# The hidden rows of a mixture-of-experts stage transposed by the DMA instead of TensorE and VectorE

## The chip, the cores and the metric

One core of a Trainium2 chip runs the whole kernel. The metric is the device time of one execution in microseconds (us). The engines are named TensorE (PE in the profile, with its weight loads as PEld), VectorE (DVE), ScalarE (ACT), GpSimd (POOL) and SyncE (SP). SP and POOL also issue DMAs; a name with a q behind it (SPq) is that engine's sequencer.

## The reference

The input `x` has 4 x 1024 rows of 1024 values. First comes a cross attention whose result is added to `x`, then a layer norm and a feed-forward part with a shared expert and eight routed ones:

```
h = layernorm(x)                                   # 4096 rows of 1024
sel, w = the two best of 8 sigmoid(h @ gate) + bias
routed row r (8192 of them): u = w[r] * h[token(r)]
  hid = silu(u @ w1[e].T) * (u @ w3[e].T)          # 704 units, bf16
  y   = hid @ w2[e].T                              # 1024 values
out = x + shared(h) + sum of the two y of a token
```

`shared` has the same form with weights of its own, in float32.

## The kernel before

The kernel runs in stages that hardly overlap on TensorE: projections and attention, the shared expert's up products together with the routing, the routed stage, and the shared expert's down products with the gather of the routed results. The change lies in the routed stage alone.

The routed rows are sorted by expert and padded to 71 tiles of 128 rows (`ET`), of which each belongs to one expert. For a tile `t`:

- SP loads the rows from memory into `g` (`load_g`, L473 to L477), six tiles ahead of their use.
- TensorE transposes them, eight blocks of 128x128 (`gt_turn`, L1499), into PSUM; ScalarE copies them to `gt`.
- TensorE multiplies `gt` with the expert's up weights (`routed_up`, L1510): 8 blocks times 4 products, 704 columns for the silu in `ps_c` and 704 in `ps_a`, as two halves of 352 each.
- ScalarE makes the silu (L878), VectorE the product `rh`, 128 rows by 704 units in bf16, padded to 768 (`routed_product`, L1246).
- TensorE transposes `rh`, six blocks of 128x128 (`ht_turn`, L1537), into PSUM, and VectorE copies them to `ht` (`ht_out`, L1239).
- TensorE multiplies `ht` with the down weights (`routed_down`, L1523), 6 blocks times 2 products of 512 columns. ScalarE and VectorE move one half each to `y`, and SP stores `y` (`store_y`, L517).

Each engine has its own written order. TensorE's is, for each `t`: `gt_turn(t + 1)`, `routed_up(t)`, `routed_down(t - 1)`, `ht_turn(t)`. So a tile's down product comes after the next tile's up product. VectorE's is `ht_out(t - 1)`, `routed_product(t)`, `y_right(t - 1)`. SP's is `load_g(t + 6)`, `store_y(t - 1)`; at `t` = 3 it also issues six loads of 512 KB, at `t` = 30 two of 1.5 MB and two of 512 KB, for the stage behind. `rh`, `ht` and `y` have two buffers each.

POOL loads the experts' weights into two sets of buffers (L656 to L668). For an expert `e` from the third on it waits until the last up product of expert `e - 2` is done, issues the up weights in two DMAs of 1408 KB, waits for the last down product of `e - 2`, issues the down weights of 1536 KB, and then waits until both have landed before it looks at the next expert. TensorE waits for these landings before an expert's first products (`g_w`, raised on L666 and L668).

Of the kernel before, what the change touches and what calls it, by code (L numbers as in the profile page):

```python
# [10 lines left out]
BF16 = mybir.dt.bfloat16  # L11
# [5 lines left out]
P = 128  # L17
# [9 lines left out]
HC = -(-HID // P)  # L27
# [3 lines left out]
ET = TOPK * TOK // P + E - 1  # L31
# [18 lines left out]
def nth(n, ring):  # L50

    return 16 * (n // ring + 1)


class Sems:


    def __init__(self, ctx, nc):
        def one(name):
            return ctx.enter_context(nc.semaphore(name))  # L60

        def ring(name, n):
            return [one(f"{name}{i}") for i in range(n)]


        self.c_pool, self.c_gate = one("c_pool"), one("c_gate")
        self.d_w, self.d_bias, self.d_gate, self.d_idle = ring("d_w", 2), one("d_bias"), one("d_gate"), one("d_idle")
        self.a_w, self.v_w = one("a_w"), one("v_w")

        self.d_c = [ring(f"d_c{p}_", 2) for p in (0, 1)]  # L70
        self.a_ch, self.v_cl = one("a_ch"), one("v_cl")
        self.p_u, self.a_uh, self.v_ul = one("p_u"), one("a_uh"), one("v_ul")
        self.d_spill = ring("d_spill", 2)

        self.d_k, self.d_q = ring("d_k", 2), ring("d_q", 4)
        self.p_en, self.v_max, self.a_exp, self.v_inv, self.a_att = (
            one(n) for n in ("p_en", "v_max", "a_exp", "v_inv", "a_att"))
        self.p_att, self.a_atth, self.v_attl = one("p_att"), one("a_atth"), one("v_attl")
        self.d_xt, self.a_xh, self.v_xl = ring("d_xt", 2), one("a_xh"), one("v_xl")
        self.d_x, self.v_bn, self.v_mv, self.g_ve, self.g_r, self.v_nm, self.a_xp = (  # L80
            ring("d_x", 3), one("v_bn"), one("v_mv"), one("g_ve"), one("g_r"), one("v_nm"), one("a_xp"))
        self.p_mm, self.v_x1, self.d_x1 = one("p_mm"), one("v_x1"), ring("d_x1", 3)
        self.v_bn2, self.v_mv2, self.g_ve2, self.g_r2, self.v_x2 = (
            one(n) for n in ("v_bn2", "v_mv2", "g_ve2", "g_r2", "v_x2"))
        self.p_x2t, self.a_x2t, self.d_x2t = one("p_x2t"), one("a_x2t"), ring("d_x2t", 2)

        self.d_s1, self.a_s1, self.v_s1 = ring("d_s1_", 2), one("a_s1"), one("v_s1")
        self.d_s2, self.a_s2, self.v_s2 = ring("d_s2_", 3), one("a_s2"), one("v_s2")

        self.p_up, self.a_sh, self.v_hs, self.d_h = one("p_up"), one("a_sh"), one("v_hs"), ring("d_h", 3)  # L90

        self.p_gate, self.a_lg, self.p_lg, self.v_lg, self.a_sig = (
            one(n) for n in ("p_gate", "a_lg", "p_lg", "v_lg", "a_sig"))
        self.v_rt, self.v_routed, self.p_rk, self.v_de, self.v_dest = (
            one(n) for n in ("v_rt", "v_routed", "p_rk", "v_de", "v_dest"))
        self.d_xo, self.v_xo, self.a_dsp, self.d_dsp = ring("d_xo", 2), one("v_xo"), one("a_dsp"), ring("d_dsp", 2 * TOPK)

        self.p_cnt, self.v_plan, self.d_tail, self.v_slot = one("p_cnt"), one("v_plan"), one("d_tail"), one("v_slot")

        self.d_wup, self.d_wdn, self.g_w = ring("d_wup", 2), ring("d_wdn", 2), one("g_w")  # L100
        self.d_g = ring("d_g", GR)
        self.p_gt, self.a_gt, self.p_ru, self.a_sil, self.v_rh = (
            one(n) for n in ("p_gt", "a_gt", "p_ru", "a_sil", "v_rh"))
        self.p_ht, self.v_ht, self.p_dn, self.a_y, self.v_y, self.d_y = (
            one("p_ht"), one("v_ht"), one("p_dn"), one("a_y"), one("v_y"), ring("d_y", 2))
        self.c_pad, self.g_turn = one("c_pad"), one("g_turn")

        self.d_wd, self.a_wd, self.v_wd = one("d_wd"), one("a_wd"), one("v_wd")
        self.d_hb, self.a_hh, self.v_hl = ring("d_hb", 2), one("a_hh"), one("v_hl")
        self.d_xd, self.d_yd, self.v_s, self.p_dd, self.v_o, self.d_o = (  # L110
            ring("d_xd", 4), ring("d_yd", 3), one("v_s"), one("p_dd"), one("v_o"), ring("d_o", 4))
# [155 lines left out]
def build(nc, x, xt, ctxt, wqk, bqk, gate_w, ebias, w13, w2, sw13, sw2, out):  # L267
# [10 lines left out]
    with ExitStack() as ctx:  # L278
        s = Sems(ctx, nc)
        m = Mem(nc, ctx)  # L280
# [62 lines left out]
        def sync_program(eng):  # L343
# [148 lines left out]
            for b in range(NB):  # L492
                for p in range(ITEMS):
                    n = b * ITEMS + p
# [19 lines left out]
                                eng.dma_start(rows_d[bass.ds(row, P), :], m.zeros[:]).then_inc(s.d_tail, 16)  # L514


            def store_y(t):  # L517
                eng.wait_ge(s.a_y, t + 1)
                eng.wait_ge(s.v_y, t + 1)
                eng.dma_start(y_d[t * P:(t + 1) * P, :], m.y[t % 2][:]).then_inc(s.d_y[t % 2], 16)  # L520
# [3 lines left out]
            for t in range(ET):  # L524
                if t + GD < ET:
                    load_g(t + GD)
                if t >= 1:
                    store_y(t - 1)
                if t == 3:
                    for c in range(HC):  # L530
                        eng.dma_start(m.wd_raw[:, c], sw2[c]).then_inc(s.d_wd, 16)
                if t == 30:
                    eng.wait_ge(s.v_wd, HC + 1)
                    for b in (0, 1):
                        for k in range(3):
                            eng.wait_ge(s.d_h[k], stored(NB * ITEMS - 3 + k))
                        eng.dma_start(m.hb[b][:], h_d[b]).then_inc(s.d_hb[b], 16)
                    for n in (0, 1):
                        eng.dma_start(m.xd[n][:], x1_d[n]).then_inc(s.d_xd[n], 16)
            store_y(ET - 1)  # L540


# [374 lines left out]
        def vector_program(eng):  # L917
# [318 lines left out]
                        route(b + 1)  # L1236


            def ht_out(t):  # L1239
                eng.wait_ge(s.p_ht, t + 1)  # L1240
                if t >= 2:
                    eng.wait_ge(s.p_dn, t - 1)
                eng.tensor_copy(m.ht[t % 2][:].rearrange("p c n -> p (c n)"),
                                m.pd[:, 1].bitcast(BF16)[:, 0:HC * P]).then_inc(s.v_ht, 1)

            def routed_product(t):  # L1246
                if t >= 2:
                    eng.wait_ge(s.p_ht, t - 1)
                for i in (0, 1):
                    eng.wait_ge(s.a_sil, 2 * t + i + 1)  # L1250
                    eng.tensor_tensor(m.rh[t % 2][:, i * HALF:(i + 1) * HALF], m.sil[:, i * HALF:(i + 1) * HALF],  # L1251
                                      m.pa[:, i, 0:HALF], ALU.mult).then_inc(s.v_rh, 1)
# [26 lines left out]

            slot_steps = slots()  # L1280
            for t in range(ET):
                if t >= 1:
                    ht_out(t - 1)
                routed_product(t)
                if t >= 1:
                    y_right(t - 1)
                if 10 <= t < 10 + HC:
                    wd_low(t - 10)
                if 20 <= t < 20 + E + 2:
                    next(slot_steps)  # L1290
                if 60 <= t < 63:
                    hidden_low(t - 60)
            ht_out(ET - 1)
            y_right(ET - 1)


# [19 lines left out]
        def tensor_program(eng):  # L1316
# [206 lines left out]
            def routed_down(t):  # L1523
                expert = eng.value_load(m.table[0:1, 1, t:t + 1], min_val=0, max_val=E - 1)
                buf = expert & 1
                eng.wait_ge(s.g_w, expert * 2 + 2)
                eng.wait_ge(s.v_ht, t + 1)
                if t >= 1:
                    eng.wait_ge(s.a_y, t)
                    eng.wait_ge(s.v_y, t)  # L1530
                for c in range(HC):
                    for i in (0, 1):
                        ins = eng.matmul(m.pb[:, i], m.ht[t % 2][:, c, :],  # L1533
                                         m.we_d[:, buf, c, i * 512:(i + 1) * 512], start=c == 0, stop=c == HC - 1)
                ins.then_inc(s.p_dn, 1)

            def ht_turn(t):  # L1537
                eng.wait_ge(s.v_rh, 2 * (t + 1))
                if t >= 1:
                    eng.wait_ge(s.v_ht, t)  # L1540
                else:
                    eng.wait_ge(s.c_pad, 2)
                to = m.pd[:, 1].bitcast(BF16)
                for c in range(HC):
                    ins = eng.transpose(to[:, c * P:(c + 1) * P], m.rh[t % 2][:, c * P:(c + 1) * P], m.ident_b[:])  # L1545
                ins.then_inc(s.p_ht, 1)

            eng.wait_ge(s.v_plan, PLAN)
            eng.wait_ge(s.v_hs, NB * ITEMS - 1)
# [1 line left out]
            for t in range(ET):  # L1551
                if t + 1 < ET:
                    gt_turn(t + 1)
                routed_up(t)
                if t >= 1:
                    routed_down(t - 1)
                ht_turn(t)
            routed_down(ET - 1)


# [69 lines left out]
```

## Time and profile before

| | us |
|---|---|
| three runs | 1925.9, 1920.76, 1925.7 |
| median | 1925.7 |
| the profiled execution | 1921.77 |
| its span | 1920.0 |
| TensorE busy in the span | 1859.3 |
| VectorE busy | 775.6 |
| mean granted clock of TensorE | 0.987 of 2.4 GHz |

The span is the time from the first profiled instruction to the last one. Busy shares are means over all stages; the routed stage lies between about 1056 and 1669 us of the span. In the time order and in the chain of waits a line says when a piece of work started, how long it took, and for merged lines how many instructions it holds. Matmuls overlap: the busy time of one contains part of its neighbours'.

### The profile page before, as it was taken

What the parts mean: (1) busy time and instruction counts of PE and PEld (TensorE: products, weight loads), DVE (VectorE), ACT (ScalarE), POOL (GpSimd) and SP (SyncE); (2) the same over time, 40 slices, a digit from 0 to 9 for tenths busy, and PEclk for the clock granted to TensorE, in tenths of its full rate; (3) what the DMA queues carried; (4) which work ended last, traced back from release to release, by engine and by line L of the source; (5) the groups of instructions that cost most, each with busy time, mean ns of one, the idle gap of its engine ahead of it and who ended that gap; (6) DMA issues with size and microseconds to landing.
All of it is one profiled execution on the core that took longest, in us unless ns stands there. A gap on an engine that the chain in (4) does not pass through costs nothing.

```text
span 1920.0 us, 29185 instructions
## 1 busy us (share of the span) xinstructions
PE 1859.3 (97%) x9959; PEld 1402.0 (73%) x9959; DVE 775.6 (40%) x1346; ACT 609.2 (32%) x813; POOL 199.2 (10%) x310
## 2 busy tenths in 40 slices
PE   8899999999999999999997999999999969999999
PEld 6688888888878777877875566666666636688887
DVE  6566665666533222222221224232222213266565
ACT  6534444444234332333322233232332213211110
POOL 0011111011102111111102000000000000122221
PEclk9999999999999999999998999999999989999999
DMA  6546554457534334333419711664257471277673
GB/s 232 178 142 202 172 164 162 160 169 247 160 115 165 111 115 148 114 107 125 143 67 272 201 65 62 160 146 169 66 127 183 121 168 54 82 254 266 238 272 149
DMA packets 130885, 300.04 MB, mean 156 GB/s; under 512 B 12224, under 2 KB 51264, under 8 KB 126656
## 3 DMA queue, kind: packets, MB, share of 16 engines
q1 hardware_dynamic: 115616, 223.72, 35.1%
q0 software_dynamic: 15136, 74.46, 14.9%
q8 instruction: 95, 1.56, 0.3%
q14 instruction: 38, 0.31, 0.0%
HBM read 226.30 MB, written 107.48 MB: 174 GB/s over the span
## 4 chain that ended last, share of the span: by engine, by line
PE 92%; DMA 5%; ACT 1%; issue 1%; DVE 1%; POOL 0%; SPq 0%; POOLq 0%; ACTq 0%; DVEq 0%
PE ps_a L1440 12%; PE ps_b L1440 11%; PE ps_b L1533 10%; PE ps_a L1386 9%; PE ps_b L1386 9%; PE ps_c L1519 8%; PE ps_a L1519 8%; PE ps_c L1572 6%; PE ps_a L1572 6%; PE ps_d L1360 3%; DMA we<-in_w 3%; PE ps_c L1354 2%; PE ps_d L1507 2%; DMA rt_g<-rows_d 1%; PE ps_d L1545 1%; PE ps_a L1328 1%
## 5 line engine op out<-in xcount | busy, mean ns | idle before, releaser
L1519 PE MATMUL ps_c<-we,rt_gt 128*128 x1136 | 264.8, 315 | 21.6 <-POOLq L666 18.6
L1440 PE MATMUL ps_a<-xt,wu 128*128 128x512 f32 x1152 | 265.3, 389 | 0.0
L1519 PE MATMUL ps_a<-we,rt_gt 128*128 x1136 | 264.6, 315 | 0.0
L1440 PEld LDWEIGHTS ps_a<-xt,wu 128*128 128x128 f32 x1152 | 216.3, 188 | 46.0
L1440 PE MATMUL ps_b<-xt,wu 128*128 128x512 f32 x960 | 226.1, 394 | 0.0
L1251 DVE TENSOR_TENSOR rt_rh<-rl_sil,ps_a 128x352 bf16<-128x352 f32 x142 | 67.5, 517 | 364.9 <-ACT rl_sil L878 364.9
L1440 PEld LDWEIGHTS ps_b<-xt,wu 128*128 128x128 f32 x960 | 181.0, 190 | 37.3
L1533 PE MATMUL ps_b<-we,rt_ht 128*128 x852 | 195.9, 380 | 3.3 <-issue 1.3
L1519 PEld LDWEIGHTS ps_c<-we,rt_gt 128*128 128x128 bf16 x1136 | 109.1, 99 | 74.6 <-issue 22.2
L1533 PEld LDWEIGHTS ps_b<-we,rt_ht 128*128 128x128 bf16 x852 | 82.9, 97 | 101.1 <-issue 21.6
L1519 PEld LDWEIGHTS ps_a<-we,rt_gt 128*128 128x128 bf16 x1136 | 111.9, 98 | 59.3
L878 ACT ACTIVATE rl_sil<-ps_c 128x352 f32<-128x352 f32 x142 | 58.1, 461 | 289.0 <-PE ps_a L1519 289.0
L1386 PE MATMUL ps_a<-att,rows_xh 128*128 128x512 f32 x512 | 139.6, 394 | 1.8 <-DVE res L927 1.8
L1386 PE MATMUL ps_b<-att,rows_xh 128*128 128x512 f32 x512 | 139.6, 394 | 0.0
L1386 PEld LDWEIGHTS ps_a<-att,rows_xh 128*128 128x128 f32 x512 | 94.1, 188 | 20.2 <-issue 2.2
L1386 PEld LDWEIGHTS ps_b<-att,rows_xh 128*128 128x128 f32 x512 | 94.1, 188 | 18.0
L678 POOL DMA_INDIRECT late_yd<-y_d,keep_slot_all x64 | 62.1, 971 | 283.0 <-DMA y_d<-rl_y 124.3
L897 ACT CAST hsplit_hh<-dh_hb 128x768 fp32r<-128x768 f32 x32 | 26.7, 834 | 199.6 <-PE ps_a L1572 103.4
L1062 DVE TENSOR_TENSOR xt<-last_st,xt 128x512 fp32r<-128x512 f32 x56 | 38.3, 693 | 118.5 <-ACT xt L807 118.3
L885 ACT CAST rl_y<-ps_b 128x512 bf16<-128x512 f32 x71 | 41.5, 585 | 136.6 <-PE ps_b L1533 132.2
L1258 DVE CAST rl_y<-ps_b 128x512 bf16<-128x512 f32 x71 | 49.1, 691 | 86.9 <-PE ps_b L1533 83.9
L1070 DVE TENSOR_TENSOR hid_hs<-hid_sh,ps_a 128x512 f32<-128x512 f32 x24 | 16.5, 687 | 158.0 <-ACT hid_sh L815 158.0
(195 smaller groups left out, 2623.4 us busy)
## 6 DMA issues: line engine op xcount, KB each, us to landing
we<-in_w POOLq DMA_DIRECT2D x16, 1408.0 KB, 14.0
y_d<-rl_y SPq DMA_DIRECT2D x71, 256.0 KB, 2.0
rows_xraw<-in_xt SPq DMA_DIRECT2D x32, 512.0 KB, 4.4
rows_xr<-in_x SPq DMA_DIRECT2D x32, 512.0 KB, 3.3
x_d<-rows_xr SPq DMA_DIRECT2D x32, 512.0 KB, 3.5
xt_d<-rows_x2t SPq DMA_DIRECT2D x32, 512.0 KB, 3.6
hid_xo<-x_d SPq DMA_DIRECT2D x32, 512.0 KB, 4.8
last_st<-xt_d SPq DMA_DIRECT2D x56, 256.0 KB, 3.6
```

The costliest lines, as they stand in the source:

```text
L678: eng.indirect_dma_start(m.yd[t % 3][:, k], None, y_d, bass.IndirectOffsetOnAxis(ap=m.slot_all[:, k, t:t + 1], axis=0)).then_inc(s.d_yd[t ...
L878: eng.activation(m.sil[:, i * HALF:(i + 1) * HALF], m.pc[:, i, 0:HALF], ACT.Silu).then_inc(s.a_sil, 1)
L885: eng.copy(m.y[t % 2][:, 0:512], m.pb[:, 0]).then_inc(s.a_y, 1)
L1251: eng.tensor_tensor(m.rh[t % 2][:, i * HALF:(i + 1) * HALF], m.sil[:, i * HALF:(i + 1) * HALF], m.pa[:, i, 0:HALF], ALU.mult).then_inc(s.v ...
L1258: eng.tensor_copy(m.y[t % 2][:, 512:], m.pb[:, 1]).then_inc(s.v_y, 1)
L1354: ins = eng.matmul(energies(u)[:, h], q, kb[:, hl, h * 512:(h + 1) * 512], start=first, stop=last)
L1360: ins = eng.transpose(m.pd[:, c // 4, (c % 4) * P:(c % 4 + 1) * P], src[:, c * P:(c + 1) * P], m.ident_f[:])
L1386: ins = eng.matmul(o[:, h], x[t % 2][:, c, :], m.att[b % 2][:, hl, c, h * 512:(h + 1) * 512], start=first and c == 0, stop=last and c == D ...
L1440: ins = eng.matmul(bank[:, i], m.wu[k][:, hw, c, :], xb[:, hx, c, :], start=first and c == 0, stop=last and c == DC - 1)
L1519: ins = eng.matmul((m.pc, m.pa)[i // 2][:, i % 2, 0:HALF], m.gt[t % 2][:, c, :], m.we_u[:, buf, c, i * HALF:(i + 1) * HALF], start=c == 0, ...
L1533: ins = eng.matmul(m.pb[:, i], m.ht[t % 2][:, c, :], m.we_d[:, buf, c, i * 512:(i + 1) * 512], start=c == 0, stop=c == HC - 1)
L1572: ins = eng.matmul(to[:, i], h[:, c, :], w[:, c, i * 512:(i + 1) * 512], start=n == 0, stop=n == len(passes) - 1)
```

## The change

Each tile's `rh` is transposed by one DMA from SBUF to SBUF, which SP issues (`turn_hidden`), and the transposes of TensorE with their copies on VectorE go. The DMA waits for both halves of `rh`, and for the down product two tiles back, which read the same `ht` buffer. `routed_down` waits for the DMA's landing (`d_ht`, one semaphore per buffer) where it waited for the copy; `routed_product` waits for the landing two tiles back before it writes `rh` again. In SP's order the DMA stands between `load_g(t + 6)` and `store_y(t - 1)`.

```diff
+            def turn_hidden(t):
+                eng.wait_ge(s.v_rh, 2 * (t + 1))
+                if t >= 2:
+                    eng.wait_ge(s.p_dn, t - 1)
+                else:
+                    eng.wait_ge(s.c_pad, 2)
+                eng.dma_start(m.ht[t % 2][:], m.rh[t % 2][:], transpose=True).then_inc(s.d_ht[t % 2], 16)
...
             for t in range(ET):
                 if t + GD < ET:
                     load_g(t + GD)
+                turn_hidden(t)
                 if t >= 1:
                     store_y(t - 1)
...
-            def ht_out(t):
-                eng.wait_ge(s.p_ht, t + 1)
-                if t >= 2:
-                    eng.wait_ge(s.p_dn, t - 1)
-                eng.tensor_copy(m.ht[t % 2][:].rearrange("p c n -> p (c n)"),
-                                m.pd[:, 1].bitcast(BF16)[:, 0:HC * P]).then_inc(s.v_ht, 1)
...
             def routed_product(t):
                 if t >= 2:
-                    eng.wait_ge(s.p_ht, t - 1)
+                    eng.wait_ge(s.d_ht[t % 2], nth(t - 2, 2))
...
-                eng.wait_ge(s.v_ht, t + 1)
+                eng.wait_ge(s.d_ht[t % 2], nth(t, 2))
...
-            def ht_turn(t):
-                eng.wait_ge(s.v_rh, 2 * (t + 1))
-                if t >= 1:
-                    eng.wait_ge(s.v_ht, t)
-                else:
-                    eng.wait_ge(s.c_pad, 2)
-                to = m.pd[:, 1].bitcast(BF16)
-                for c in range(HC):
-                    ins = eng.transpose(to[:, c * P:(c + 1) * P], m.rh[t % 2][:, c * P:(c + 1) * P], m.ident_b[:])
-                ins.then_inc(s.p_ht, 1)
```

The calls of `ht_out` and `ht_turn` go with them.

## Rows read from the trace of the kernel before

**Rows 1.** The page, part 1: busy us, share of the span, instructions.

```profile
PE 1859.3 (97%) x9959; PEld 1402.0 (73%) x9959; DVE 775.6 (40%) x1346; ACT 609.2 (32%) x813; POOL 199.2 (10%) x310
```

**Rows 2.** Groups by line, 1056 to 1669: busy, mean ns, idle before, its enders.

```profile
L1519 PE MATMUL ps_c<-we,rt_gt 128*128 x1136 | 264.8, 315 | 21.6 <-POOLq L666 18.6 <-POOLq L668 2.7 <-issue 0.3
...
L1243 DVE COPY rt_ht<-ps_d 128x768 bf16<-128x768 bf16 x71 | 39.0, 549 | 1.3 <-PE ps_d L1545 0.6 <-DVE slt_slot L1206 0.3
L1545 PE MATMUL ps_d<-keep_ident_b,rt_rh 128*128 128x128 bf16 x426 | 35.4, 219 | 1.5 <-DVE rt_rh L1251 1.5
```

**Rows 3.** Chain of waits through the routed stage: start us, us, what.

```profile
1105.29 2.72 PE ps_b L1533 x12
...
1206.64 0.34 PE ps_d L1545 x6
1206.97 0.45 PE ps_d L1507 x8
1212.19 2.66 PE ps_b L1533 x12
...
1327.67 2.72 PE ps_b L1533 x12
```

**Rows 4.** The 71 stores of `y`, L520: their issues, and time to landing.

```profile
L520 SPq DMA_DIRECT2D y_d<-rl_y x71: 319/320/332, 1075.8 to 1669.8; - x71
...
DMA to landing us min/median/max: 2.0/2.0/16.0
```

**Rows 5.** Order of time, two tiles: start us, us, engine, line, operation [idle before].

```profile
1204.59 0.95 DVE L1251 TENSOR_TENSOR rt_rh<-rl_sil,ps_a 128x352 bf16<-128x352 f32 x2 [4.97 <-ACT rl_sil L878]
...
1207.44 0.33 SPq L520 DMA_DIRECT2D y_d<-rl_y  x1
...
1208.54 0.34 SPq L477 DMA_DIRECT2D rt_g<-rows_d  x1
...
1212.10 2.76 PE L1533 MATMUL ps_b<-we,rt_ht 128*128 x12
...
1212.80 0.95 DVE L1251 TENSOR_TENSOR rt_rh<-rl_sil,ps_a 128x352 bf16<-128x352 f32 x2 [4.96 <-ACT rl_sil L878]
...
1214.69 0.50 PE L1545 MATMUL ps_d<-keep_ident_b,rt_rh 128*128 128x128 bf16 x6
...
1215.03 0.61 PE L1507 MATMUL ps_d<-keep_ident_b,g 128*128 128x128 bf16 x8
```

**Rows 6.** Landings of two row loads, L477, issued at 1096.76 and 1317.79.

```profile
DMA to landing us min/median/max: 8.7/8.7/8.7
...
DMA to landing us min/median/max: 11.9/11.9/11.9
```

**Rows 7.** POOL in order of time: issues of up weights, three of seven.

```profile
1055.19 1.07 POOL L623 DMA_DIRECT2D we<-in_w  x2 [30.54 <-DMA rt_g<-rows_d]
...
1204.59 1.07 POOL L623 DMA_DIRECT2D we<-in_w  x2 [147.55 <-PE ps_a L1519]
...
1518.44 1.05 POOL L623 DMA_DIRECT2D we<-in_w  x2 [46.62 <-PE ps_a L1519]
```

**Rows 8.** DMA queues from 1211 to 1217 us: packets, MB, share of 16 engines.

```profile
q0 software_dynamic: 114, 1.10, 86.9%
q1 hardware_dynamic: 112, 0.23, 11.0%
```

**Rows 9.** Landings of the store issued at 1207.44 and the row load at 1208.54.

```profile
DMA to landing us min/median/max: 11.2/11.2/11.2
...
DMA to landing us min/median/max: 18.8/18.8/18.8
```

**Rows 10.** Landings of the two up weight DMAs of L623 at 1204.59 and 1205.10.

```profile
DMA to landing us min/median/max: 10.2/13.7/17.3
```

**Rows 11.** A stretch behind TensorE's idle time: us, busy by engine, clock, DMA share, GB/s.

```profile
1564.80:1568.00 3.20, 3.12 (x13) 1.72 (x14) 0.00 (x0) 0.00 (x0) 0.00 (x0) 0.57 0.94 200
```

More of the change, by code:

```diff
@@ L103, in __init__ @@
             one(n) for n in ("p_gt", "a_gt", "p_ru", "a_sil", "v_rh"))
-        self.p_ht, self.v_ht, self.p_dn, self.a_y, self.v_y, self.d_y = (
-            one("p_ht"), one("v_ht"), one("p_dn"), one("a_y"), one("v_y"), ring("d_y", 2))
+        self.d_ht, self.p_dn, self.a_y, self.v_y, self.d_y = (
+            ring("d_ht", 2), one("p_dn"), one("a_y"), one("v_y"), ring("d_y", 2))
         self.c_pad, self.g_turn = one("c_pad"), one("g_turn")
@@ L1281, in vector_program @@
             for t in range(ET):
-                if t >= 1:
-                    ht_out(t - 1)
                 routed_product(t)
@@ L1292, in vector_program @@
                     hidden_low(t - 60)
-            ht_out(ET - 1)
             y_right(ET - 1)
@@ L1535, in routed_down @@
                 ins.then_inc(s.p_dn, 1)
-            def ht_turn(t):
-                eng.wait_ge(s.v_rh, 2 * (t + 1))
-                if t >= 1:
-                    eng.wait_ge(s.v_ht, t)
-                else:
-                    eng.wait_ge(s.c_pad, 2)
-                to = m.pd[:, 1].bitcast(BF16)
-                for c in range(HC):
-                    ins = eng.transpose(to[:, c * P:(c + 1) * P], m.rh[t % 2][:, c * P:(c + 1) * P], m.ident_b[:])
-                ins.then_inc(s.p_ht, 1)
             eng.wait_ge(s.v_plan, PLAN)
@@ L1556, in tensor_program @@
                     routed_down(t - 1)
-                ht_turn(t)
             routed_down(ET - 1)
```

## The prediction

> **What bounds the kernel now.** I read the page's busy shares first, then the lines of the routed stage, the chain of waits through it, the order of time of two routed tiles, and last where DMAs land. TensorE is busy 97% of a span of 1920.0 us, VectorE 40% [rows 1]: a gain must come off TensorE. The routed stage is 71 tiles from 1056 to 1669 us; apart from one wait of 18.6 us for an expert's weights TensorE hardly idles in it [rows 2]. The reader is to see three things. The chain through a tile is down product, six transposes, eight transposes, up product, with the six at 0.34 us [rows 3]. VectorE's copies are on no chain: 39.0 us of work with 1.3 us of waiting before it [rows 2]. And the DMA queues have two faces: a 256 KB store of `y` lands in 2.0 us at the median but in 16.0 at worst [rows 4].
>
> **What is removed.** Six transposes a tile. Their busy time (35.4 us) overlaps their neighbours; the path pays from the first one's start to the first `gt` transpose: 1215.03 - 1214.69 = 0.34 us [rows 5], which the chain has too [rows 3]. 71 x 0.337 = 23.9 us. The tiles between 1518 and 1546 us, about three, end in the weight wait, whose DMA chain does not get shorter: 1.0 us of that is lost, 22.9 stay. Nothing new is late at the seam: the `up` product after it needs `rh` of the tile before, done at 1212.80 + 0.95 = 1213.75, and would start at 1215.4 - 0.3 = 1215.1. The copies' 39 us are worth nothing, since VectorE waits anyway.
>
> **What is added.** One DMA of 192 KB a tile on SP's queue, between product and down product. The slack: the product of the first tile in [rows 5] ends at 1204.59 + 0.95 = 1205.54; its down product starts at 1212.10; less the 0.34 that vanish, 6.2 us for issue, transfer and landing. SP then issues, behind the waiting transpose, the store of the previous `y` (ready 1.9 us later, at 1207.44) and the load of rows six tiles ahead; both have a tile or more to spare, so an issue of up to some 5 us costs nothing there. `ht` and `rh` are two deep and their waits are long satisfied.
>
> No row shows an SBUF-to-SBUF transpose. In quiet stretches the bounds are 2.0 us (the `y` store, 128 rows, a third more bytes) and 11.9 us (a row load behind 4 MB) [rows 4, 6]. I take 3 to 5, nearer the store, as it has its partition layout; that is under 6.2, so a quiet tile gains its 0.34. The Trainium skill (Advanced Engine Details and Errata, X-Bar Transpose) says that transposing DMAs go as fast as plain ones; by that it would be about 2 us and the sum the same. No run here shows it.
>
> **Weight loads are not quiet.** For each expert from the third on, POOL issues 2.8 MB of up weights when the last up product of the expert two before is done, and 1.5 MB of down weights at its last down product: 1204.59, 1270.48, 1418.99, 1460.42, 1518.44 us and on [rows 7]. While they run the packet counts are 114 of the weight queue against 112 of SP's in 6 us [rows 8]: packets of 11 or 12 KB and rows of 2 KB (4-byte records among them) take turns one for one. 112 in 6 us over 16 engines is one row per engine in about 0.9 us, and 8 rows an engine make the 11.2 us of the store issued at 1207.44. The row load issued behind it at 1208.54 takes 18.8 and lands at 1227.4 [rows 9]. A transpose joins this same queue.
>
> Take the load at 1204.59. The transpose of that tile is issued at about 1205.6, its down product wants it at 1212.10 - 0.34 = 1211.8. The next transpose stands behind the row load of 1208.54.
> - If it moves in 8 pieces an engine, as the store: 11.2 us, landing at 1216.8, 5.0 late. The down weights, issued after this down product, are then 5 us late too, and SP's queue drains in the gap, so the second transpose is 0 to 3.7 us late (1227.4, plus about 1 of its own, against 1224.7, where TensorE would be); I take 1.8. Together 6.8.
> - In few, large pieces (3 an engine): the first is just in time. The second can't pass the row load, so 1227.4 plus nearly 3 for its own, against a need at 1211.8 + 2.6 + 0.45 + 4.8 = 1219.7: about 10.
> - In many small ones (16 and more): the first waits until the up weights have landed, 1205.1 + 17.3 = 1222.4 [rows 10]: 10.6 late, and the second finds an empty queue.
>
> So 6.8 to 10.6 a load; I take 9, as two of three shapes give 10. Four loads (1204, 1270, 1418, 1460): 36 us. The fifth, at 1518, is followed by a DMA chain that sets TensorE's start at 1564.9 anyway, and its weights move sooner on the emptier queue: 0, at worst another 9. The first tile's transpose meets the loads issued from 1055.19 on [rows 7]: between nothing and a whole wait of 10.6, I take 5. Two tiles stand behind big loads in SP's own queue: a row load issued at 1096.76 lands 8.7 later, at 1105.5, against a need at 1105.29 - 0.34 = 1104.95; one at 1317.79 lands 11.9 later, at 1329.7, against 1327.67 - 0.34 = 1327.3 [rows 3, 6]. With a little of their own, 1.5 + 3 = 4.5 us. A wait of 9 us may also drop TensorE's clock: after the idle 1545 to 1564.8 the next 3.2 us had a granted clock of 0.57 of 2.4 GHz [rows 11], which is 3.2 x 0.43 = 1.4 us of work; for four waits 5.5, between 0 and twice that.
>
> The sum, on the profiled execution (1921.8 us around its span of 1920.0): 1921.8 - 22.9 + 36 + 5 + 4.5 + 5.5 = 1949.9, so **1950**. The runs' median, 1925.7, lies 3.9 above the profiled one, inside their spread.
>
> **The rivals.**
> *Hidden everywhere, so faster.* If the transpose does not stand in SP's order (another ring, or pieces that overtake the rows), few large pieces beside the weights land in about 6 us and only the two one-offs are left: 1921.8 - 22.9 = 1898.9 to 1903.4. It decides at 6.2 us from product to landing under load. For it: TensorE is the bound and the landing in quiet is short. Against: the two DMAs of [rows 9] landed in the order in which SP issued them, after 11.2 and 18.8 us.
> *Too long in quiet stretches as well.* If a transpose takes D over 6.2 us anywhere, each down product waits; since the next product was already made before that wait, two tiles share one excess, (D - 6.2) / 2 a tile. Some 50 of 71 tiles lie outside load windows. With D = 9 (a row load at 8.7 to 11.9 is the nearest long one): 50 x 1.4 = 70, so 2020. With 12, 145 more than the forecast. Against it speaks the store's median of 2.0 us [rows 4]. The Trainium skill (VectorE: DVE Perf Modes, The three transpose paths) gives a DMA transpose of 128x128 as 1309 ns; an estimate from it, six in a row, is 7.9 us, and by that the time would be 1950 + 50 x 0.8 = 1990. No trace here shows one.
> *Nearly even.* The store-like shape with no clock loss and no wait behind the row load: 1921.8 - 22.9 + 4 x 5 + 3 = 1922.
>
> **Chances and range.** The forecast, waits in the load windows: 0.55, its own range 1935 (6.8 a load, no clock loss) to 1975 (10.6, the fifth load and the first tile at 9 each, twice the clock loss). Hidden: 0.17. Too long in quiet: 0.22. Nearly even: 0.06. A change of 0.3%, 5.8 us, is about what a measurement of this kernel can tell from none. Faster 0.17, same 0.06, slower 0.77. The range from 1905 to 2030 leaves out most of the hidden case (0.12) and the tail of the long one (0.08).
>
> **What would show it.** Right: L1545 and L1243 gone; quiet tiles 0.34 us shorter; waits of L1533 for the DMA of `rt_ht`, 5 to 12 us each, once or twice behind each pair of weight issues, and few elsewhere; a median landing of `rt_ht` under 6 us with a maximum over 10. Wrong: landings under 6.2 us next to weight loads (hidden), or a median above 6.2 (too long everywhere); or SP's queue held for more than 5 us by one issue, with row loads late.

## The result

| | before | after |
|---|---|---|
| runs, us | 1918.41 to 1925.9 | 1982.51 to 1990.14 |
| median of four | 1923.23 | 1985.88 |
| the profiled execution | 1921.77 | 1988.69 |
| its span | 1920.0 | 1986.9 |
| mean granted clock of TensorE | 0.987 | 0.968 |

The changed kernel takes 1.033 times as long (interval 1.0295 to 1.0365). The forecast was 1950, a loss of 28 us on the profiled execution; it lost 67. The sign was right and the waits came where they were expected, but the size was not: four terms of the price and the fifth weight load, taken as free, were too small.

The page of the changed kernel: span, busy time of the engines, DMA packets.

```profile
span 1986.9 us, 28264 instructions
...
PE 1854.9 (93%) x9533; PEld 1383.5 (70%) x9533; DVE 741.3 (37%) x1275; ACT 603.8 (30%) x813; POOL 197.4 (10%) x310
...
DMA packets 187681, 313.95 MB, mean 158 GB/s; under 512 B 69024, under 2 KB 108064, under 8 KB 183456
```

TensorE has 426 instructions less [rows 1] and only 4.4 us less of busy time, although the removed transposes had 35.4 [rows 2]; something else became longer. The routed stage by line says what. In the changed kernel the down product is L1532 and the up product L1518.

Groups by line of the changed kernel, 1040 to 1740 us: busy, mean ns | idle before, and its enders.

```profile
L1518 PE MATMUL ps_c<-we,rt_gt 128*128 x1136 | 264.8, 315 | 18.4 <-POOLq L675 13.0 <-POOLq L677 4.0 <-ACT rt_gt L880 1.4
...
L1532 PE MATMUL ps_b<-we,rt_ht 128*128 x852 | 212.2, 402 | 80.9 <-issue 50.5 <-DMA rt_ht<-rt_rh 28.3 <-POOLq L677 1.5
```

The same view of the kernel before, down products (the up product's row is in [rows 2]):

```profile
L1533 PE MATMUL ps_b<-we,rt_ht 128*128 x852 | 195.9, 380 | 3.3 <-issue 1.3 <-DVE rt_ht L1243 1.2 <-POOLq L666 0.3
```

The balance: six transposes a tile, -23.9; idle time before down products, 80.9 - 3.3 = +77.6; down products themselves, 212.2 - 195.9 = +16.3; idle time before up products, 18.4 - 21.6 = -3.2. Together 66.8, and the spans differ by 66.9. So the gain is there, to within the 1 to 2 us that such a balance leaves open, and what ate it is the waits for the DMA and slower products behind them. Over half of these waits are booked under "issue", where the profile names no releaser: the order of time shows their places.

Order of time on TensorE, seven of the 71 down products, changed kernel: start us, us, [idle before].

```profile
1081.92 5.01 PE L1532 MATMUL ps_b<-we,rt_ht 128*128 x12 [10.29 <-DMA rt_ht<-rt_rh]
...
1231.65 5.24 PE L1532 MATMUL ps_b<-we,rt_ht 128*128 x12 [10.61 <-issue]
...
1309.27 5.30 PE L1532 MATMUL ps_b<-we,rt_ht 128*128 x12 [10.59 <-issue]
...
1364.29 5.30 PE L1532 MATMUL ps_b<-we,rt_ht 128*128 x12 [4.48 <-DMA rt_ht<-rt_rh]
...
1473.83 5.30 PE L1532 MATMUL ps_b<-we,rt_ht 128*128 x12 [12.07 <-issue]
...
1528.69 5.20 PE L1532 MATMUL ps_b<-we,rt_ht 128*128 x12 [11.84 <-DMA rt_ht<-rt_rh]
...
1598.91 4.23 PE L1532 MATMUL ps_b<-we,rt_ht 128*128 x12 [10.35 <-issue]
```

These seven are the first tile, the five experts whose weights are loaded while earlier tiles run (1231, 1309, 1473, 1528, 1598), and the tile behind SP's own big loads (1364). A down product takes 2.76 us elsewhere [rows 5]; here 4.2 to 5.3. The sum of these seven excesses is 16.3, the whole of the term above.

Everywhere else a tile is what was hoped for. The chain of waits in a quiet stretch (start us, us, what) goes from the down product straight to the `gt` transposes, where [rows 3] has 0.34 us between them. The period is 7.81 us; the shortest in the kernel before is 8.15:

```profile
1390.60 2.59 PE ps_b L1532 x12
1393.19 0.45 PE ps_d L1506 x8
...
1398.41 2.59 PE ps_b L1532 x12
```

The 71 transposing DMAs of the changed kernel: issue time on SP in ns (min, median, max), and time to landing.

```profile
L523 SPq DMA_TRANSPOSE rt_ht<-rt_rh x71: 1217/1246/5842, 1066.4 to 1730.0; - x71
...
DMA to landing us min/median/max: 2.7/2.8/23.0
```

2.8 us in the median, well inside the slack of 6.2. Two that were issued behind the up weights of 1213.72, at 1214.70 and at 1222.63, landed after

```profile
DMA to landing us min/median/max: 16.6/16.6/16.6
...
DMA to landing us min/median/max: 10.7/10.7/10.7
```

Order of time on POOL and SP around that load: start us, us, what.

```profile
1213.72 1.07 POOL L632 DMA_DIRECT2D we<-in_w  x2 [155.72 <-PE ps_a L1518]
...
1214.70 1.56 SPq L523 DMA_TRANSPOSE rt_ht<-rt_rh  x1
...
1222.63 5.10 SPq L523 DMA_TRANSPOSE rt_ht<-rt_rh  x1
...
1237.47 0.53 POOL L635 DMA_DIRECT2D we<-in_w  x1 [22.69 <-PE ps_b L1532]
```

The first transpose is issued 1 us behind the up weights and lands at 1231.3, and the down product starts at 1231.65. POOL can ask for the down weights only behind that product, 23.8 us after the up weights.

The DMA queues from the issue of the transpose to 1219 us, and in the wait, 1220 to 1226 us: packets, MB, share of 16 engines.

```profile
q0 software_dynamic: 65, 0.73, 95.1%
...
q0 software_dynamic: 128, 1.26, 99.2%
q1 hardware_dynamic: 127, 0.03, 3.9%
```

Up to 1219, for 4.3 us after the issue, SP's queue moved nothing; in a quiet stretch, for the transpose issued at 1392.18, its packets begin after 1.2 us. Why they begin late beside the weights stays open. Then SP's queue moved 127 packets of 256 bytes while the weights moved 128 of some 10 KB: one for one, a pair in 6 x 16 / 128 = 0.75 us on each engine. A transpose is 192 KB, so 768 such packets, 48 on an engine; the page agrees, since its packets under 512 bytes rose from 12224 to 69024, by 800 a tile (32 still smaller ones are with them). At 0.75 us a pair 48 turns would take 36 us; the up weights, 16 packets of 11 KB an engine, are through before that, and the transpose ends with them: behind all five loads the first transpose lands 0.6 us after the up weights.

### The profile page after: what moved, and what is told of

Its sections match the earlier page's. It is cut to its first block, busy times and chain, and to the rows that moved or that the text cites. A ratio compares the mean times of both kernels' runs of the same rounds, so it can differ in the third digit from the quotient of the medians.

```text
span 1986.9 us, 28264 instructions
## 1 busy us (share of the span) xinstructions
PE 1854.9 (93%) x9533; PEld 1383.5 (70%) x9533; DVE 741.3 (37%) x1275; ACT 603.8 (30%) x813; POOL 197.4 (10%) x310
## 2 busy tenths in 40 slices
DMA packets 187681, 313.95 MB, mean 158 GB/s; under 512 B 69024, under 2 KB 108064, under 8 KB 183456
## 4 chain that ended last, share of the span: by engine, by line
PE 88%; DMA 5%; issue 4%; ACT 1%; DVE 1%; POOL 0%; SPq 0%; POOLq 0%; ACTq 0%; DVEq 0%
PE ps_a L1439 12%; PE ps_b L1439 10%; PE ps_b L1532 10%; PE ps_a L1385 9%; PE ps_b L1385 9%; PE ps_c L1518 8%; PE ps_a L1518 8%; PE ps_a L1559 6%; PE ps_c L1559 6%; PE ps_d L1359 3%; DMA rt_ht<-rt_rh 2%; PE ps_c L1353 2%; PE ps_d L1506 1%; PE ps_a L1327 1%; DMA rt_g<-rows_d 1%
## 5 line engine op out<-in xcount | busy, mean ns | idle before, releaser
L1532 PE MATMUL ps_b<-we,rt_ht 128*128 x852 | 212.2, 402 | 80.9 <-issue 50.5
L1518 PE MATMUL ps_c<-we,rt_gt 128*128 x1136 | 264.8, 315 | 18.4 <-POOLq L675 13.0
L1518 PE MATMUL ps_a<-we,rt_gt 128*128 x1136 | 264.2, 314 | 0.0
L1532 PEld LDWEIGHTS ps_b<-we,rt_ht 128*128 128x128 bf16 x852 | 86.7, 102 | 191.3 <-issue 117.8
L1518 PEld LDWEIGHTS ps_c<-we,rt_gt 128*128 128x128 bf16 x1136 | 109.0, 98 | 71.5 <-issue 19.2
L1518 PEld LDWEIGHTS ps_a<-we,rt_gt 128*128 128x128 bf16 x1136 | 111.8, 98 | 59.4
L894 ACT CAST rl_y<-ps_b 128x512 bf16<-128x512 f32 x71 | 41.5, 585 | 231.5 <-PE ps_b L1532 231.5
L1385 PE MATMUL ps_a<-att,rows_xl 128*128 128x512 f32 x256 | 79.8, 393 | 0.0
```

Source lines behind the costliest of these rows:

```text
L894: eng.copy(m.y[t % 2][:, 0:512], m.pb[:, 0]).then_inc(s.a_y, 1)
L1385: ins = eng.matmul(o[:, h], x[t % 2][:, c, :], m.att[b % 2][:, hl, c, h * 512:(h + 1) * 512], start=first and c == 0, stop=last and c == D ...
L1518: ins = eng.matmul((m.pc, m.pa)[i // 2][:, i % 2, 0:HALF], m.gt[t % 2][:, c, :], m.we_u[:, buf, c, i * HALF:(i + 1) * HALF], start=c == 0, ...
L1532: ins = eng.matmul(m.pb[:, i], m.ht[t % 2][:, c, :], m.we_d[:, buf, c, i * 512:(i + 1) * 512], start=c == 0, stop=c == HC - 1)
```

## The experiments

**Without the reloads.** To see how much of the loss belongs to weight loads: neither kernel loads weights for the experts from the third on. Both were edited alike.

```diff
-                    load_up(e)
                     eng.wait_ge(s.p_dn, last)
                     eng.sem_inc(s.g_turn, 1)
-                    load_down(e)
-                eng.wait_ge(s.d_wup[e % 2], 32 * (e // 2 + 1))
+                eng.wait_ge(s.d_wup[e % 2], 32)
...
```

> The kernel before without the loads of the experts' weights from the third expert on (those tiles use the weights that lie in the buffers). Both theories: the wait of 18.6 us for the last expert's weights and the slow products behind it go, so 1921.8 - 18.6 - 1.4 = about 1902 us. It is the reference for the next run.

> The changed kernel without the same loads. Theory A (a transpose moves in 48 pieces of 256 bytes on each DMA engine, and beside a weight load each piece waits for one weight piece): the long landings remain only at the first tile (the loads of experts 0 and 1 stay) and behind SP's own two big loads. Quiet gain 71 x 0.337 = 24, against some 12.5 for the first tile and 9 for the two others with their slow clock: within 8 us of the run without reloads of the kernel before. Theory B (the transposing DMA loses time in all tiles, by slowing the other DMAs or by holding SP): it stays 30 us or more above that run, as the pair with reloads does (63).

Measured: 1898.0 for the kernel before (ratio to it 0.9881, 0.9864 to 0.9898) and 1900.3 for the changed one (0.9894, 0.9878 to 0.9911). The distance of 63 us shrinks to 2. Waits of TensorE, changed kernel without reloads (total us, times, longest):

```profile
PE ps_b L1530 <- DMA rt_ht<-rt_rh: 18.4, 3, 11.9
```

Its landings go from 2.7 to 16.5 us, with a median of 2.8. So the loads of the later experts are the cause of some 60 us. Of the three waits of this line one is the first tile's, 11.9, one stands behind SP's second group of loads, 4.8, and one, 1.6, is the last tile's; another of 2.9 behind SP's first group is booked under "issue". With the slower products behind them they use up what the transposes gave: even with no later weight load the change brings nothing.

**Weights in small pieces.** If turns are taken packet by packet, smaller weight packets shorten each turn. The same bytes, in rows of 1408 and 1024 bytes:

```diff
-                for cs in (slice(0, DC // 2), slice(DC // 2, DC)):
-                    eng.dma_start(m.we_u[:, e % 2, cs, :], w13[e][:, cs, :]).then_inc(s.d_wup[e % 2], 16)
+                for k in range(2):
+                    cols = slice(k * (2 * HID // 2), (k + 1) * (2 * HID // 2))
+                    eng.dma_start(m.we_u[:, e % 2, :, cols], w13[e][:, :, cols]).then_inc(s.d_wup[e % 2], 16)
...
-                eng.dma_start(m.we_d[:, e % 2], w2[e]).then_inc(s.d_wdn[e % 2], 16)
+                for k in range(2):
+                    cols = slice(k * (D // 2), (k + 1) * (D // 2))
+                    eng.dma_start(m.we_d[:, e % 2, :, cols], w2[e][:, :, cols]).then_inc(s.d_wdn[e % 2], 16)
...
```

> The changed kernel, weights in pieces of 1408 bytes (up) and 1024 bytes (down) per descriptor instead of 11264 and 12288, same bytes. Theory A: 48 turns cost about 48 x 0.125 = 6 us in place of 16; a transpose beside the up weights lands in 8 to 10 us, the waits are 2 to 3 us at two or three tiles of a load, the clock does not fall: about 1943 us (1930 to 1955). Theory B2 (any traffic of that volume holds the transposes back until the load is over, whatever its pieces): waits of 10 us remain, 1975 or more.

Measured: 1960.3, ratio 1.0210 (1.0192 to 1.0227): some 25 us better than the changed kernel, and above the range expected, 1930 to 1955. Queues from 1206 to 1209 us, and the landing of a transpose issued at 1199.54:

```profile
q0 software_dynamic: 357, 0.50, 93.0%
q1 hardware_dynamic: 358, 0.09, 23.1%
...
DMA to landing us min/median/max: 11.6/11.6/11.6
```

The counts are again equal, and a pair now takes 3 x 16 / 357 = 0.134 us. That is the turn-taking, shown at another size. 48 turns of 0.134 are 6.5 us, and a landing of 8 to 10 was expected; here too SP's queue moves nothing for the first 4.2 us after the issue, which the expectation had left out. Waits of TensorE:

```profile
PE ps_b L1535 <- issue: 41.5, 28, 6.8
...
PE ps_b L1535 <- DMA rt_ht<-rt_rh: 14.0, 3, 7.4
PE ps_b L1535 <- POOLq L680: 12.9, 4, 3.7
```

Most of the 41.5 under "issue" are waits of 5.9 to 6.8 us behind the five loads, where 2 to 3 were expected. Beside the waits for the transposes, 7.4 us at most, there are now four for the down weights, which land later in this form. That second wait was not expected, and neither was the clock: eleven down products behind waits of 3.3 to 7.4 us ran slow, by 17 us together, as much as in the changed kernel.

**The down product two tiles later.** The same landings, more slack: TensorE makes tile t's down product behind the up product of t + 2. `y` and its store move with it, and POOL reports an expert's up weights before it waits for the last down product of the expert two before.

```diff
                 routed_up(t)
-                if t >= 1:
-                    routed_down(t - 1)
+                if t >= 2:
+                    routed_down(t - 2)
+            routed_down(ET - 2)
             routed_down(ET - 1)
...
```

> The changed kernel with TensorE's down product two tiles behind the up product instead of one, and the down weights' load issued after the up weights have landed. Theory A: landings next to loads stay at 16 to 18 us, but the slack grows from 6.2 to about 13 us, so that a wait shrinks from 10.6 to some 3.5 us and leaves the clock up; the wait for the last expert grows by about 5: 1921.8 - 23 + 5 x 3.6 + 1.5 + 5 = about 1923 us (1912 to 1935). A theory in which the loss is not the lateness of the transposes, but something that they do to the other engines or DMAs, expects no gain over the changed kernel: 1975 or more.

Measured: 1935.6, ratio 1.0073 (1.0051 to 1.0094), 50 us better than the changed kernel, still slower than the kernel before, and just above the range expected, 1912 to 1935. Waits of TensorE, and landings:

```profile
PE ps_b L1536 <- DMA rt_ht<-rt_rh: 23.1, 6, 5.0
PE ps_c L1522 <- POOLq L673: 23.1, 1, 23.1
...
DMA to landing us min/median/max: 2.7/2.8/17.4
```

The transposes land as late as before, and only 3 to 5 us of it is left as waits: a wait is landing minus slack. The clock was expected to stay up, and in five of the six cases it didn't. The down products behind the waits of 3.10 and 3.91 us (us, busy by engine, clock, DMA share, GB/s):

```profile
1219.90:1222.40 2.50, 2.50 (x14) 1.20 (x14) 0.45 (x2) 0.00 (x0) 0.00 (x0) 1.00 0.91 291
1287.20:1292.00 4.80, 4.80 (x13) 1.77 (x13) 0.33 (x1) 0.00 (x0) 0.00 (x0) 0.50 0.45 146
```

Another price stands in the second line of the waits, the wait for the last expert's weights: 18.6 before [rows 2], 23.1 here, since POOL asks for them behind down weights that are asked for a tile later.

**From ScalarE's queue.** The rival "hidden everywhere" hung on another ring. The DMA is issued by ScalarE behind the silu:

```diff
...
                 routed_silu(t)
+                turn_hidden(t)
...
```

> The changed kernel, the transposes issued by ScalarE behind its silu, on its own DMA queue, so that no row load or store of SP stands in front of them. Theory A (48 turns beside weight pieces): the first transpose of a load still lands 15 us or more after its issue, the waits of 10 us stay: 1970 to 1995. Rival (a ring of its own hides them, which the prediction named as the way to a faster kernel): landings under 7 us, 1900 to 1910. If SP's order matters besides, only the small second waits of a load (0.8 to 1.5 us) go.

Measured: 2004.7, ratio 1.0435 (1.0414 to 1.0457): slower still, above the range expected, 1970 to 1995. Issues on ScalarE's queue, what that queue moved, the landing of the transpose issued at 1221.48, behind the weights of 1220.49, and waits of TensorE:

```profile
L905 ACTq DMA_TRANSPOSE rt_ht<-rt_rh x71: 1227/1227/7177, 1067.4 to 1749.9; - x71
...
q10 hardware_dynamic: 56800, 13.97, 4.0%
...
DMA to landing us min/median/max: 17.6/17.6/17.6
...
PE ps_b L1532 <- issue: 69.9, 36, 12.6
PE ps_b L1532 <- DMA rt_ht<-rt_rh: 34.0, 4, 14.0
```

No relief: the transposes move in a queue of their own, q10, and land no sooner beside the weights, 17.6 us after the issue where SP's took 16.6. The Trainium skill (DMA: Bandwidth & Descriptors, Issuing engines are not separate DMA queues) says that DMAs run interleaved on the same 16 engines whoever issues them; this run agrees. That it is 19 us slower than from SP is likely due to ScalarE being held by the issue, up to 7.2 us, ahead of its other work; that was not tested alone.

**Both remedies.** The later down product and the small pieces together.

> The down product two tiles behind the up product (as e4), and the weights in pieces of 1408 and 1024 bytes (as e3). Theory A: landings of 12 to 13 us beside loads meet a slack of about 13, so the six waits for transposes of e4 (23.1 us in its trace) shrink to 3 or less; the weights land 3 to 4 us later, which the last expert's wait pays once or twice: 1934.6 - 21 + 6 = about 1919 us (1908 to 1930). If the waits of e3 and e4 had another cause than lateness, the two edits would not add up: 1935 or more.

Measured: 1908.0, ratio 0.9933 (0.9916 to 0.9951): 0.7% faster than the kernel before, and at the edge of what was expected. Waits of TensorE, and landings:

```profile
PE ps_c L1525 <- POOLq L676: 33.8, 3, 23.8
...
PE ps_b L1539 <- DMA rt_ht<-rt_rh: 0.6, 1, 0.6
...
DMA to landing us min/median/max: 2.7/3.7/12.6
```

With landings of at most 12.6 us and a tile more of slack, one wait of 0.6 us is left for the DMA, and those under "issue" are 0.6 us at most too. The longest wait is for the last expert's weights, 23.8.

**Small pieces alone, in the kernel before.** The control for the last run; the edit of the weight loads, without the change.

> The control for e6: the kernel before, with TensorE's transposes, and the weights in pieces of 1408 and 1024 bytes. If the gain of e6 comes from the transposes, small pieces alone bring nothing here: no engine waits for SP's landings beside loads, and the chain of loads that the last expert waits for gets some 5 us longer: about 1925 (1917 to 1930). If small pieces were a gain by themselves: under 1912.

Measured: 1916.4, ratio 0.9981 (0.9972 to 0.9990). A slight loss was expected and a slight gain came. The likely reason is the first five row loads of the routed stage, which landed after 6 to 10 us in place of 19 to 24; that was not tested alone. Between the medians of this run and of the one with both remedies lie 8.4 us, and their intervals do not overlap: this part belongs to the transposing DMAs with their slack, and the smaller rest of that gain to the pieces.

**TensorE beside the loads.** If only the tiles near loads lose, they can keep the old transposes. 20 of the 71 tiles, named by number for this input, do; 51 use the DMA.

```diff
-                turn_hidden(t)
+                if t not in TP:
+                    turn_hidden(t)
...
+                if t in TP:
+                    ht_turn(t)
```

> Both ways in one kernel: 20 tiles, fixed by the order of the tiles in this input (0, 1, 4, 31 and two to four behind each weight load), keep TensorE's transposes and VectorE's copies, the other 51 take the DMA. Theory A: no wait for a transpose anywhere, gain 51 x 0.337 = 17.2 us: 1921.8 - 17.2 = 1904.6 (1899 to 1911), the first version faster than the kernel before. Theory B (the transposing DMAs cost something in quiet tiles too): above 1915.

Measured: 1906.2, ratio 0.9921 (0.9902 to 0.9940), inside the range expected. The 51 DMAs, their landings, and the only wait for them:

```profile
L536 SPq DMA_TRANSPOSE rt_ht<-rt_rh x51: 1217/1241/2124, 1083.2 to 1650.4; - x51
...
DMA to landing us min/median/max: 2.8/2.8/4.4
...
PE ps_b L1561 <- DMA rt_ht<-rt_rh: 1.7, 1, 1.7
```

The one wait is the last tile's, 1.7, where the kernel before waited 1.2 for the copy. 51 x 0.337 = 17.2 us, less these 0.5, are 16.7. The ratio is 0.79% of some 1920 us: 15.2 came, 11.5 to 18.8. This is the gain term of the prediction, measured by itself. Its list of tiles fits one routing only; a kernel for any input would have to choose the path at run time, which was not tried. It and the run with both remedies have overlapping intervals: which is faster isn't told by these runs.

**The next weights asked for earlier.** In the two kernels with the later down product, POOL asks for the next expert's up weights before it waits for the down weights to land.

```diff
...
+                if 1 <= e < E - 1:
+                    last = eng.value_load(m.ends[0:1, e - 1:e], min_val=1, max_val=ET)
+                    eng.wait_ge(s.p_ru, last)
+                    eng.sem_inc(s.g_turn, 1)
+                    load_up(e + 1)
                 eng.wait_ge(s.d_wdn[e % 2], 16 * (e // 2 + 1))
...
```

> As e4, and POOL asks for the next expert's up weights before it waits for the landing of this one's down weights. Only the wait for the last expert (23.1 us in e4) can shrink, by the 14 us between the issue of the sixth expert's down weights (1547.3) and that of the last one's up weights (1561.5) less what both take from the same DMA engines: about 6 us: 1929 (1920 to 1934).

> e6, and POOL asks for the next expert's up weights before it waits for the landing of the down weights. In e6 the last up weights were issued 1.2 us after the landing at 1529.6 and landed at 1547.6; without that gap the wait of 23.8 us for them shrinks by 2 to 4 us: about 1905 (1900 to 1909).

Measured: with whole weights 1932.6, ratio 1.0063 (1.0046 to 1.0080); with small pieces 1910.0, ratio 0.9934 (0.9920 to 0.9948). The wait for the last expert's weights, whole weights first:

```profile
PE ps_c L1522 <- POOLq L668: 19.4, 1, 19.4
```

```profile
PE ps_c L1525 <- POOLq L671: 27.8, 3, 19.7
```

It falls from 23.1 to 19.4 and from 23.8 to 19.7. No gain can be told from this: the ratios of both kernels have intervals that overlap with those without the edit (1.0073 and 0.9933), and the second lies just above the range expected, 1900 to 1909. In the second kernel 2.5 of the 4 us went to a down product behind a wait of 4.05 us for the last expert's down weights, which took 5.30 us at a granted clock of 0.50; without the edit the one behind the wait of 3.8 us at that place ran at its usual pace. The rest stays open.

## Why the prediction was wrong

In its main line the forecast's mechanism held: a gain of 0.34 us in every quiet tile, eaten by waits beside weight loads. The sum missed by 38.8 us on the profiled execution (1988.7 against 1949.9), and every term of the price but the issue on SP was too small.

- **The gain, right.** 22.9 forecast; the balance above closes with 23.9, and the run with 51 such tiles gave 15.2 (11.5 to 18.8) where 16.7 was to be had.
- **The quiet landing, right.** 3 to 5 us were taken, under the slack of 6.2; it is 2.8. With that the rival "too long in quiet stretches" falls. So does the estimate of 7.9 us from the Trainium skill (VectorE: DVE Perf Modes, The three transpose paths): its 1309 ns for 128x128 does not go six times into 128x768, and the measurement decides.
- **An issue of up to 5 us on SP costs nothing, right.** One of 5.1 stands above; the next store of `y` went out at 1237.69, ten us after that issue ended. Four issues took 5.1 to 5.8 us, more than the 5 named as a sign of being wrong, but no row load was late behind them: TensorE's only waits for rows, 8.6 us, end before 1053 us.
- **A weight load, 9 us each, mis-sized.** Of the three shapes the two with fewer pieces were weighed in; the third, many small pieces, holds: 48 an engine, so the transpose lands with the up weights. The first shape had an error besides: eight turns at the 0.86 us that [rows 8] gives are 6.9 us, not the 11.2 of [rows 9]. The rest lies outside the turns; in the changed kernel 4.3 us passed before the first packet. The four loads cost 11.6, 10.6, 12.9 and 13.7 us of waiting, 48.7 together in place of 36. The first waits are 10.6 to 12.1, where the third shape gives 10.6; the rest is later transposes, 0.8 to 1.8 us late behind three of the loads, for which an empty queue had been assumed. Missed: 12.7. With it falls the rival "nearly even", which had the store's shape.
- **The fifth load, taken as nothing.** The step said that its wait is swallowed by the last expert's weight wait, whose DMA chain would not move back. It cost 11.1 us (10.35 and 0.78), and the wait for the last expert's weights fell only from 18.6 to 14.5 (13.0 ahead of its up product, 1.5 ahead of a down product). The chain did move: POOL's request for the down weights stands behind the late down product. Requests of weights on POOL, in order of time:

```profile
1581.18 1.05 POOL L632 DMA_DIRECT2D we<-in_w  x2 [46.18 <-PE ps_a L1518]
1603.72 0.53 POOL L635 DMA_DIRECT2D we<-in_w  x1 [21.49 <-PE ps_b L1532]
1616.31 1.05 POOL L632 DMA_DIRECT2D we<-in_w  x2 [12.06 <-PE ps_a L1518]
```

  The request of the down weights follows that of the up weights by 22.5 us, and POOL, which waits for each landing, asks for the last expert's weights 35.1 us after it asked for the fifth load. Before, POOL waited 9.8 us between the two requests of the fifth load where it now waits 21.5. Missed: 11.1 - 4.1 = 7.0.
- **The first tile, 5 us.** Of the two ends named, nothing and a whole wait, it was the whole wait, 10.3. Missed: 5.3.
- **The two one-offs, 4.5 us.** 2.1 and 4.5, so 6.6. Missed: 2.1.
- **The clock, 5.5 us.** Taken as four waits at 1.4 us, the price of one row [rows 11]. Seven down products ran slow, 2.3 us each on average, 16.3 together: more waits than four, and mostly a whole down product at half the clock behind them. Missed: 10.8.

12.7 + 7.0 + 5.3 + 2.1 + 10.8 = 37.9, against a miss of 38.8; with the gain at 23.9, 1.0 more than forecast, some 2 us stay unplaced. The rival "hidden everywhere" was closed twice: its large pieces are pieces of 256 bytes, and another queue lands no sooner. The two errors of judgement are those of the loads: the shape was chosen by a vote of three cases in place of the size of a piece, and a wait was said to hide behind a chain that the wait itself delays.

The granted clock around the wait at 1231 us, changed kernel: stretch, us, busy by engine, clock, DMA share, GB/s.

```profile
1221.00:1226.00 5.00, 0.04 (x1) 0.00 (x0) 0.95 (x2) 0.82 (x2) 0.00 (x0) 1.00 1.02 213
1226.00:1231.60 5.60, 0.00 (x0) 0.00 (x0) 0.00 (x0) 0.00 (x0) 0.00 (x0) 0.54 1.01 218
1231.60:1236.70 5.10, 5.05 (x12) 1.88 (x13) 0.00 (x0) 0.00 (x0) 0.00 (x0) 0.50 0.26 70
1236.70:1241.70 5.00, 5.00 (x40) 3.43 (x39) 0.69 (x1) 1.50 (x2) 0.53 (x1) 1.00 0.67 117
```

TensorE stood idle for 10.6 us; in the second half of that the granted clock is at 0.54, and the whole down product behind it runs at 0.50 of 2.4 GHz, which is 1.2. After it the clock is back at 1.00. [rows 11] had shown the same fall with the same cause, and was read as a loss of part of 3.2 us where a whole down product doubles.

## What to carry to other kernels

A DMA with a deadline that shares the DMA engines with bulk loads lands after the number of its own pieces times the time of one piece of the bulk load, or with the end of that load if that is sooner, and in this kernel some 4 us passed before its first piece; count all three before replacing work of an engine by it, and compare with the slack from producer to consumer, not with its quiet landing. More slack (one tile of software pipelining) or smaller pieces in the bulk load each took back a part of the loss; only both together, or leaving the old path where loads run, made the kernel faster than before, by 0.7 to 0.8%. Another queue was no remedy. A wait that delays a request behind it is not hidden by a later wait of that same chain, and most waits of over 3 us here had a second price in the clock.

## What the runs showed of the hardware

- A transposing DMA of 128x768 bf16 from SBUF to SBUF goes in 768 packets of 256 bytes. Alone it lands after 2.7 to 2.8 us; a 256 KB store takes 2.0 [rows 4]. Its issue holds the sequencer of SP 1.2 us, where a plain store takes 0.32 [rows 4], and up to 5.8 beside loads. The Trainium skill (Advanced Engine Details and Errata, X-Bar Transpose) puts transposing DMAs level with plain ones. These rows differ, and the measurement decides: the transpose is a little slower alone, and beside a weight load it took 16.6 us where a store took 11.2 [rows 9].
- Two queues took turns packet for packet in both stretches that were read: 128 against 127 with 256 bytes against some 10 KB, 357 against 358 with 256 bytes against 1.4 KB. The Trainium skill (DMA: Bandwidth & Descriptors, Queues, rings and completion order) says that an engine goes round between the queues that have work; both stretches agree.
- Beside a weight load SP's queue moved its first packet 4.2 and 4.3 us after the issue of a transpose, where it took 1.2 us in a quiet stretch.
- TensorE's clock fell to 0.50, the lower of its two levels, behind short waits too: a wait of 4.5 us was followed by a down product of 5.3 us, waits of 10 us and more by ones of 4.2 to 5.3, and one of 3.9 us by one at 0.50; behind one of 3.1 us the clock was at 1.00.
